# The delta rule's masked scores divided among three engines, in a new walk

**Profile.** One profiled execution on the slowest core, in us unless ns is written; L12 is line 12 of the kernel. 1 busy time (PEld: TensorE's weight loads), 2 busy tenths in 40 slices (PEclk: granted clock), 3 DMA queues, 4 the chain that ended last, 5 costly groups with the idle time before them and its releaser, 6 DMA issues.

```text
span 1007.5 us, 22013 instructions
## 1 busy us (share of the span) xinstructions
PE 934.0 (93%) x7958; PEld 595.9 (59%) x7958; DVE 742.4 (74%) x2882; ACT 648.8 (64%) x1477; POOL 336.2 (33%) x720
## 2 busy tenths in 40 slices
PE   6988999998986889999999999999977989999996
PEld 3867675644433456667776746565334555777665
DVE  2555879899999976867564887878999996766416
ACT  5489989886542325579888857766432356777764
POOL 3866333634122012645233313041420022442122
PEclk9799999999987879999999999999987999999998
...
GB/s 310 171 1 1 2 1 11 43 80 6 113 119 75 44 74 12 44 11 22 1 12 9 3 1 1 63 22 122 88 105 66 67 23 10 11 11 1 11 1 32
DMA packets 77692, 45.44 MB, mean 45 GB/s; under 512 B 53008, under 2 KB 68880, under 8 KB 77328
## 3 DMA queue, kind: packets, MB, share of 16 engines
...
## 4 chain that ended last, share of the span: by engine, by line
PE 58%; DVE 26%; ACT 8%; POOL 4%; issue 3%; DMA 1%; SPq 0%; POOLq 0%; ACTq 0%; DVEq 0%
PE psum L1103 7%; PE psum L560 5%; DVE sol_t L1595 4%; DVE pool L1590 4%; PE psum L922 4%; PE psum L996 4%; PE psum L1093 4%; PE psum L861 3%; DVE pool L1533 3%; ACT pool L1825 3%; PE psum L1087 2%; PE psum L1089 2%; PE psum L833 2%; PE psum L835 2%; PE psum L569 2%
## 5 line engine op out<-in xcount | busy, mean ns | idle before, releaser
L1811 ACT ACTIVATE pool<-psum 128x512 f32<-128x512 f32 x144 | 83.3, 595 | 60.0 <-PE psum L922 24.4
L1825 ACT ACTIVATE pool<-pool,small 128x128 f32<-128x128 f32 x224 | 92.0, 488 | 36.6 <-POOL small L2192 36.5
L2187 POOL TENSOR_SCALAR small<-small 128x4 f32<-128x4 f32 x88 | 23.6, 268 | 248.7 <-DVE small L1175 246.4
L922 PE MATMUL psum<-pool,firw 128*32 128x512 f32 (+7 forms) x960 | 105.5, 585 | 0.0
L560 PE MATMUL psum<-sb_const,pool 128*128 128x128 f32 x672 | 99.7, 284 | 4.3 <-ACT pool L1892 1.4
L560 PEld LDWEIGHTS psum<-sb_const,pool 128*128 128x128 f32 x672 | 79.2, 146 | 33.6 <-issue 21.9
L2190 POOL TENSOR_TENSOR small<-small,minus_half 128x4 f32<-128x4 f32 x88 | 92.7, 1053 | 7.3
L996 PE MATMUL psum<-pool,sb_l1a 128*128 128x512 f32 x192 | 91.0, 627 | 0.0
L1103 PEld LDWEIGHTS psum<-sb_l1f,pool 128*128 128x128 f32 x640 | 77.6, 192 | 12.5 <-issue 10.8
L1103 PE MATMUL psum<-sb_l1f,pool 128*128 128x128 f32 x640 | 82.9, 278 | 0.0
L1406 DVE TENSOR_TENSOR pool<-pool,psum 128x512 f32<-128x512 f32 x80 | 52.7, 681 | 38.0 <-ACT pool L2097 20.8
...
## 6 DMA issues: line engine op xcount, KB each, us to landing
...
```

The costliest lines, as they stand in the source:

```text
L922: m = e.matmul(b4(f.ap)[32 * c:32 * c + 32, :, 4 * kg:], firw[:, col, :], vsh[:, c, :, 0:P - 4 * kg], start=n == 0, stop=n == len(kgs) - 1)
L1811: e.activation(slot(g, i), f.ap, ACT.Copy).then_inc(f.emptied, 1)
L1825: m = e.activation(dst[:, part(b)], src[:, part(b)], ACT.Identity, bias=v["nm"][:, b:b + 1], scale=v["r"][:, b:b + 1])
```

**Timings so far.**

- time, median of 3 runs: 1006.45 us (1005.59 to 1011.67)
- profiled execution: 1009.33 us, span 1007.5 us
- TensorE (PE) busy: 934.0 us, 93%
- VectorE (DVE) busy: 742.4 us, 74%
- ScalarE (ACT) busy: 648.8 us, 64%
- GpSimd (POOL) busy: 336.2 us, 33%
- chain that ended last, by engine: PE 58%, DVE 26%, ACT 8%, POOL 4%

**Computes.**

```python
q, k = _l2norm(q), _l2norm(k)
A = einsum('bhncd,bhned->bhnce', kb, k)            # inside each chunk of 32
T = eye + tril(A, -1)
inv = solve_triangular(T, eye, lower=True, unit_diagonal=True)
u, w = inv @ v, inv @ kb
def step(S, xs):                                   # over the chunks of a sequence
    q_i, k_i, u_i, w_i = xs
    att = where(strict_upper, 0.0, q_i @ k_i.T)    # the masked scores
    u_adj = u_i - w_i @ S
    o = q_i @ S + att @ u_adj
    S = S + k_i.T @ u_adj
    return S, o
```

**Change tried.** Before, VectorE reads each head's scores from PSUM, multiplies them by the mask and writes them to pool, one operation per head. After, it does so for heads 2 and 3 only. Heads 0 and 1 are copied from PSUM to their slots by ScalarE, which frees the banks, and GpSimd then multiplies both slots by the mask in place. The product b_o waits for GpSimd's semaphore too. The walk is replaced by another order of the same 1,799 steps (of the list, its first line is shown on either side).

```diff
 ORDER = """
-a_y/0 a_y/1 a_load/0 s_a a_ga/0 a_ga/1 a_s0/0 a_km/0 a_km/1 a_kt/0 a_s0/1 a_err/0 a_kt/1 a_dots/0 a_y/2 a_y/3 a_err/1
+a_y/0 s_a a_ga/0 a_s0/0 a_y/1 a_km/0 a_kt/0 a_err/0 a_ga/1 a_s0/1 a_km/1 a_dots/0 a_y/2 a_y/3 a_kt/1 a_err/1 a_c/0
...
@@ tensor @@
         def b_o(g, k):
             o.wait_ge(sem("u_scaled"), g + 1)
             got("b_at", g, "h3")
+            o.wait_ge(sem("scores_masked"), g + 1)
             f = begin("b_o", g)
@@ vector @@
         def b_at(g, k):
-            for h in range(NH):
+            for h in range(NH // 2, NH):
                 f = full("b_at", g, f"h{h}")
                 e.tensor_tensor(b4(slot(g, 8 + h)), b4(f.ap), rep_b(up), ALU.mult).then_inc(f.emptied, 1)
@@ scalar @@
+        def b_at(g, k):
+            for h in range(NH // 2):
+                f = full("b_at", g, f"h{h}")
+                e.activation(slot(g, 8 + h), f.ap, ACT.Copy).then_inc(f.emptied, 1)
@@ gpsimd @@
+        def b_at(g, k):
+            settle()
+            for h in range(NH // 2):
+                f = fill("b_at", g, f"h{h}")
+                o.wait_ge(f.emptied, f.n)
+                m = e.tensor_tensor(b4(slot(g, 8 + h)), b4(slot(g, 8 + h)), rep_b(up), ALU.mult)
+            m.then_inc(*mark("scores_masked", g + 1))
```

More of the change, by code:

```diff
@@ L94 @@
-g_b1/3 f_mu/5 f_hid.5/4 f_e.5/4 f_lg/6 f_d.0/4 g_d.1/3 g_h.4/3 g_d.2/3 g_b2/3 f_lt/6 f_d.1-2/4 g_d.3/3 f_d.3-4/4
-g_wd/3 f_cnt/5 f_gl/5 f_mu/6 g_b3.0/3 g_h.5/3 f_d.5/4 g_b3.1/3 f_out/4 f_hid.2/7 f_hid.0-2/5 f_gw/5 g_b4/3 f_na/4
-b_tr/4 f_cnt/6 f_gl/6 f_e.0/5 f_hid.3-4/7 f_hid.3/5 f_e.1-2/5 g_b5/3 b_v/4 b_vs/4 b_sh/4 b_ez/4 g_d.4-5/3 g_e0/3
-f_e.3/5 g_e1/3 f_hid.4/5 f_e.4/5 f_hid.5/5 f_e.5/5 f_lg/7 f_gw/6 b_k/4 g_b6/3 f_lt/7 g_h.6/3 f_e.0/6 g_h.7-8/3
-f_d.0-1/5 f_e.1/6 b_ks/4 f_e.2/6 g_d.6/3 b_k2/4 f_mu/7 b_q/4 b_qs/4 b_q2/4 f_e.3-5/6 f_d.2-4/5 g_na/2 f_d.5/5 f_d.0/6
@@ L99 @@
-g_d.7/3 f_d.1-2/6 f_out/5 g_h.9/3 b_ss/4 g_out/1 g_d.8/3 f_cnt/7 f_na/5 f_d.3-5/6 g_b7/3 b_qn/4 b_gg/4 g_d.9/3 g_e2/3
-g_e3/3 b_tr/5 f_gl/7 b_fir.0/4 g_out/2 b_q/5 b_vT/4 b_v/5 b_vs/5 f_out/6 g_st/3 b_k/5 b_fir.1-2/4 f_gw/7 f_na/6
-b_fir.3/4 b_sh/5 b_tr/6 b_ez/5 f_e.0-3/7 b_ks/5 b_q/6 b_kk/4 b_v/6 f_d.0-2/7 f_hid.5/7 f_e.4-5/7 b_k/6 b_ag/4 b_qs/5
-f_d.3-5/7 f_out/7 b_sol/4 b_x.0-1/4 b_q2/5 b_k2/5 b_x.2-4/4 b_vs/6 b_x.5-7/4 b_ks/6 b_fir.0/5 b_x.8/4 b_k2/6 b_sh/6
-b_ez/6 b_x.9-24/4 b_qs/6 b_q2/6 b_x.25-28/4 b_ss/5 b_fir.1/5 b_ss/6 b_x.29/4 f_na/7 g_na/3 b_vT/5 g_out/3 b_x.30-36/4
@@ L104 @@
-b_qn/5 b_x.37-38/4 b_qn/6 b_x.39/4 b_gg/5 b_x.40-42/4 b_vT/6 b_fir.2-3/5 b_kk/5 b_ag/5 b_fir.0/6 b_x.43-61/4 b_xo/4
-b_rs/4 b_tr/7 b_v/7 b_q/7 b_k/7 b_qs/7 b_q2/7 b_sol/5 b_x.0-5/5 b_gg/6 b_xt/4 b_x.6/5 b_ks/7 b_x.7/5 b_vs/7 b_x.8-16/5
-b_fir.1-3/6 b_k2/7 b_x.17-18/5 b_kk/6 b_x.19-20/5 b_rl/4 b_u.0/4 b_x.21-25/5 b_p.0/4 b_ss/7 b_x.26-33/5 b_u.1/4 b_sh/7
-b_ez/7 b_x.34-40/5 b_fir.0/7 b_p.1/4 b_x.41-44/5 b_qn/7 b_x.45/5 b_ag/6 b_x.46/5 b_u.2/4 b_x.47-51/5 b_sol/6 b_x.0/6
-b_x.52/5 b_x.1-2/6 b_x.53/5 b_x.3/6 b_x.54/5 b_x.4-5/6 b_x.55/5 b_x.6/6 b_x.56/5 b_x.7/6 b_x.57/5 b_x.8/6 b_x.58/5
@@ L109 @@
-b_x.9-10/6 b_x.59/5 b_x.11/6 b_x.60-61/5 b_fir.1/7 b_x.12/6 b_xo/5 b_rs/5 b_x.13-14/6 b_xt/5 b_x.15-19/6 b_rl/5
-b_p.2/4 b_vT/7 b_x.20-23/6 b_gg/7 b_x.24-27/6 b_fir.2-3/7 b_u.3/4 b_x.28-30/6 b_kk/7 b_x.31-35/6 b_at/4 b_x.36/6
-b_us/4 b_x.37-40/6 b_u.0/5 b_x.41-43/6 b_o/4 b_x.44-47/6 b_p.0/5 b_x.48/6 b_oT/4 b_x.49/6 b_ag/7 b_u.1/5 b_x.50/6
-b_sol/7 b_x.0/7 b_x.51/6 b_x.1-2/7 b_x.52/6 b_x.3/7 b_x.53/6 b_x.4/7 b_p.1/5 b_x.5/7 b_x.54/6 b_x.6/7 b_x.55/6
-b_x.7-10/7 b_x.56/6 b_x.11/7 b_x.57/6 b_x.12/7 b_x.58/6 b_x.13/7 b_x.59/6 b_x.14/7 b_x.60/6 b_x.15-16/7 b_x.61/6
@@ L114 @@
-b_x.17/7 b_xo/6 b_oF/4 b_x.18-21/7 b_rs/6 b_x.22-25/7 b_u.2/5 b_x.26-30/7 b_r.0/4 b_p.2/5 b_x.31/7 b_xt/6 b_rl/6
-b_x.32-34/7 b_at/5 b_x.35/7 b_u.3/5 b_x.36-41/7 b_r.1/4 b_x.42/7 b_us/5 b_x.43-44/7 b_u.0/6 b_o/5 b_x.45-48/7 b_p.0/6
-b_x.49-52/7 b_u.1/6 b_x.53/7 b_oT/5 b_x.54-55/7 b_lg/4 b_p.1/6 b_x.56-59/7 b_lt/4 b_x.60/7 b_oF/5 b_x.61/7 b_xo/7
-b_w/4 b_mx.0/4 b_rs/7 b_u.2/6 b_xt/7 b_mx.1-3/4 b_ac/4 b_rl/7 b_r.0/5 b_p.2/6 b_ms/4 b_at/6 b_r.1/5 b_u.0/7 b_u.3/6
-b_lg/5 b_on/4 b_us/6 b_lt/5 b_p.0/7 b_w/5 b_nF/4 b_o/6 b_u.1/7 b_wo/4 y_k/4 b_p.1/7 b_mx.0/5 b_oT/6 b_u.2/7 y_v/4
@@ L119 @@
-b_mx.1/5 b_na/4 b_p.2/7 b_oF/6 b_mx.2-3/5 y_tr/4 b_ac/5 b_u.3/7 b_at/7 y_q/4 b_r.0/6 b_us/7 b_ms/5 y_sc/4 y_ex/4
-b_r.1/6 y_pT/4 b_o/7 b_lg/6 b_on/5 b_nF/5 b_oT/7 b_lt/6 y_pv/4 b_oF/7 b_w/6 y_na/4 b_mx.0-1/6 y_k/5 b_mx.2/6 b_r.0/7
-b_mx.3/6 b_ac/6 b_ms/6 b_wo/5 b_on/6 b_r.1/7 g_tr/4 y_k/6 y_v/5 y_v/6 b_nF/6 b_lg/7 g_h.0-1/4 g_b0/4 b_wo/6 b_na/5
-y_tr/5 g_h.2/4 g_d.0/4 b_lt/7 g_b1/4 y_q/5 g_h.3/4 g_d.1/4 b_na/6 g_lg/4 g_wd/4 y_sc/5 b_w/7 b_mx.0/7 y_ex/5 g_b2/4
-g_h.4/4 g_d.2/4 g_h.5/4 b_mx.1-2/7 g_d.3/4 y_pT/5 g_b3.0/4 y_tr/6 b_mx.3/7 g_b3.1/4 y_q/6 b_ac/7 b_ms/7 g_b4/4 y_sc/6
@@ L124 @@
-y_ex/6 b_on/7 y_pv/5 g_d.4/4 g_h.6/4 g_d.5/4 g_h.7-8/4 g_b5/4 y_k/7 b_nF/7 g_e0/4 g_d.6-8/4 b_wo/7 y_v/7 y_na/5 g_tr/5
-y_pT/6 g_b6/4 b_na/7 g_b0/5 y_pv/6 g_h.9/4 g_h.0-1/5 g_b1/5 y_tr/7 y_na/6 g_h.2/5 g_d.0/5 g_h.3/5 g_d.1/5 g_h.4/5
-y_q/7 g_b2/5 g_tr/6 g_d.2/5 y_sc/7 y_ex/7 g_lg/5 g_d.9/4 g_b3.0/5 g_wd/5 g_b0/6 y_pT/7 g_h.0/6 y_pv/7 g_b7/4 g_h.5/5
-g_e1/4 g_d.3/5 g_h.6/5 g_e2/4 y_na/7 g_d.4/5 g_h.7/5 g_d.5/5 g_e3/4 g_st/4 g_d.6/5 g_e0/5 g_e1/5 g_tr/7 g_b3.1/5
-g_b4/5 g_b0/7 g_b1/6 g_h.1-2/6 g_h.0/7 g_b1/7 g_h.1-2/7 g_h.8/5 g_na/4 g_b2/6 g_b2/7 g_lg/6 g_d.0/6 g_h.3/6 g_d.0/7
@@ L129 @@
-g_h.3/7 g_d.1/7 g_d.1/6 g_b3.0/6 g_d.2-3/7 g_h.4-5/7 g_b3.1/6 g_b4/6 g_b5/5 g_b6/5 g_b3.0-1/7 g_b4/7 g_wd/6 g_d.2-3/6
-g_h.4-5/6 g_h.6/7 g_h.6/6 g_d.4/6 g_b5/6 g_b5/7 g_h.7/6 g_d.7-8/5 g_d.5/6 g_h.9/5 g_d.6/6 g_h.8-9/6 g_b7/5 g_e2/5
-g_lg/7 g_wd/7 g_d.7-8/6 g_b6/6 g_b6/7 g_d.9/5 g_d.9/6 g_e3/5 g_st/5 g_b7/6 g_e2/6 g_e0/6 g_e1/6 g_e3/6 g_na/5 g_out/4
-g_out/5 g_d.4/7 g_e0/7 g_d.5/7 g_e1/7 g_h.7/7 g_d.6/7 g_h.8-9/7 g_st/6 g_b7/7 g_e2/7 g_d.7-9/7 g_e3/7 g_na/6 g_st/7
-g_na/7 g_out/6 g_out/7
+a_y/0 s_a a_ga/0 a_s0/0 a_y/1 a_km/0 a_kt/0 a_err/0 a_ga/1 a_s0/1 a_km/1 a_dots/0 a_y/2 a_y/3 a_kt/1 a_err/1 a_c/0
@@ new lines @@
+a_s0/2 a_ga/2 a_ga/3 c_v/0 c_v/1 a_dots/1 a_s1/0 a_y/6 a_s0/3 s_m s_x a_km/2 a_out/0 c_v/2 a_km/3 a_kt/2 a_kt/3 a_y/7
+a_c/1 a_s0/6 a_err/2 a_err/3 a_s0/7 a_dots/2 s_f a_s1/1 a_na/0 a_load/0 s_b1 a_out/1 a_dots/3 x_tr/0 a_ga/6 a_ga/7
+c_v/3 x_q/0 c_v/6 c_v/7 x_v/0 a_na/1 a_c/2 x_sc/0 a_s1/2 x_tr/1 s_b2 x_q/1 x_ex/0 a_out/2 x_v/1 x_sc/1 x_pT/0 x_ex/1
+a_km/6 a_km/7 x_pv/0 a_na/2 a_c/3 x_pT/1 x_na/0 s_y a_s1/3 a_kt/6 x_pv/1 s_g1 x_hF/0 x_tr/2 a_err/6 a_kt/7 c_q/0
+a_dots/6 x_na/1 x_q/2 a_err/7 c_sc/0 c_ex/0 x_hF/1 s_g2 x_v/2 x_sc/2 a_out/3 c_pT/0 x_ex/2 a_na/3 c_q/1 c_pv/0
@@ new lines @@
+a_dots/7 a_c/6 c_na/0 x_pT/2 x_tr/3 c_sc/1 c_hF/0 c_w1/0 c_ex/1 a_s1/6 x_pv/2 c_ft/0 x_q/3 s_g3 c_pT/1 a_c/7 x_na/2
+x_sc/3 c_fa/0 s_g4 x_hF/2 a_s1/7 x_ex/3 a_out/6 a_out/7 x_v/3 c_nb/0 c_q/2 a_na/6 c_pv/1 x_pT/3 c_sc/2 f_tr/0 a_na/7
+f_lg/0 x_pv/3 c_ex/2 x_tr/6 x_tr/7 f_lt/0 f_mu/0 c_na/1 f_hid.0/0 x_na/3 x_q/6 f_hid.1-4/0 x_hF/3 f_cnt/0 f_hid.5/0
+c_hF/1 f_gl/0 x_q/7 x_sc/6 c_pT/2 c_q/3 c_w1/1 x_sc/7 x_ex/6 c_sc/3 f_gw/0 c_ft/1 c_pv/2 c_ex/3 f_e.0-2/0 x_v/6
+f_e.3-4/0 f_d.0/0 c_fa/1 c_pT/3 f_e.5/0 x_v/7 c_na/2 x_ex/7 c_pv/3 f_d.1-5/0 f_out/0 c_nb/1 x_pT/6 x_pT/7 f_tr/1
@@ new lines @@
+c_na/3 x_pv/6 f_lg/1 f_lt/1 f_na/0 c_hF/2 c_hF/3 x_pv/7 f_mu/1 b_tr/0 x_na/6 f_hid.0/1 c_w1/2 x_hF/6 f_hid.1-2/1
+f_cnt/1 b_k/0 x_na/7 c_q/6 b_v/0 f_gl/1 c_ft/2 c_w1/3 f_hid.3-5/1 x_hF/7 b_q/0 b_ks/0 b_k2/0 f_gw/1 c_q/7 f_e.0-2/1
+c_sc/6 b_vs/0 b_sh/0 c_fa/2 b_ez/0 c_sc/7 b_qs/0 b_q2/0 f_d.0-2/1 c_ex/6 b_ss/0 f_e.3-5/1 c_ft/3 c_nb/2 b_vT/0
+f_d.3-5/1 f_out/1 c_pT/6 f_tr/2 c_ex/7 b_fir.0/0 c_pv/6 b_qn/0 b_gg/0 f_lg/2 c_fa/3 c_na/6 b_fir.1-2/0 f_na/1 c_pT/7
+f_lt/2 f_mu/2 f_hid.0-1/2 c_hF/6 b_tr/1 c_nb/3 c_pv/7 c_w1/6 b_v/1 f_tr/3 b_k/1 f_hid.2-3/2 c_ft/6 b_vs/1 f_cnt/2
@@ new lines @@
+b_sh/1 c_na/7 b_q/1 b_ks/1 f_lg/3 f_gl/2 c_fa/6 b_ez/1 b_qs/1 c_hF/7 b_fir.3/0 b_kk/0 b_ag/0 f_lt/3 f_gw/2 f_hid.0/3
+c_w1/7 f_e.0-1/2 f_hid.4-5/2 b_q2/1 b_sol/0 c_ft/7 f_e.2-3/2 f_d.0-1/2 f_e.4-5/2 b_x.0-6/0 f_d.2/2 b_k2/1 b_vT/1
+f_d.3-5/2 b_x.7-9/0 f_mu/3 b_x.10-11/0 c_nb/6 f_out/2 a_load/1 a_load/2 c_park/6 b_x.12-13/0 b_fir.0-1/1 f_hid.1/3
+f_cnt/3 c_fa/7 b_x.14-15/0 f_gl/3 b_x.16-18/0 b_fir.2/1 b_x.19-21/0 f_hid.2-3/3 f_na/2 b_x.22/0 f_hid.4/3 b_ss/1
+f_gw/3 b_tr/2 b_x.23-25/0 b_qn/1 b_x.26-27/0 b_gg/1 b_k/2 b_x.28/0 b_v/2 b_x.29-30/0 f_hid.5/3 b_vs/2 b_sh/2
@@ new lines @@
+b_x.31-43/0 b_fir.3/1 b_kk/1 b_ag/1 b_x.44/0 b_sol/1 b_x.45/0 f_e.0-3/3 b_q/2 b_x.46-49/0 f_d.0/3 f_e.4-5/3
+b_x.50-51/0 f_d.1-2/3 b_x.52/0 c_nb/7 b_x.53/0 b_ks/2 b_k2/2 b_x.54/0 f_d.3/3 b_x.55-57/0 b_ez/2 b_fir.0/2 b_qs/2
+b_q2/2 c_park/7 f_d.4/3 b_x.58/0 f_d.5/3 f_out/3 b_x.59-60/0 f_na/3 b_x.61/0 b_vT/2 b_xo/0 b_x.0-7/1 b_fir.1-2/2
+b_x.8-12/1 b_tr/3 b_x.13-20/1 b_rs/0 b_x.21-24/1 b_ss/2 b_rl/0 b_v/3 b_qn/2 b_x.25-26/1 b_vs/3 b_gg/2 b_x.27-28/1
+b_q/3 b_x.29/1 b_fir.3/2 b_xt/0 b_u.0/0 b_sh/3 b_x.30-31/1 b_kk/2 b_ag/2 b_x.32-33/1 b_p.0/0 b_x.34-40/1 b_u.1/0
```

71 lines of the change are left out of this document (69 added, 2 removed).

**Predicted.** Where the delta rule ends, TensorE was said not to be the limit, with VectorE busy 91.40 of 100 us from 700 to 800 us. Sum: 1006.45 - 4.5 + 1.5 = 1003.5 us, range 995 to 1010.

**Outcome.** The edit cost 0.98% of the run time.

The kernel after takes 1018.88 us (median of 6 runs, 1014.24 to 1023.11), the kernel before 1007.87 us beside it (6 runs, 1005.59 to 1011.67). The ratio is 1.0098, with a 95% interval of 1.0075 to 1.012: slower by about 10 us (the medians lie 11.0 us apart). The profiled execution took 1016.24 us, its span is 1014.4 us.

The account below looks back on a forecast made before the run.

Parts of the forecast that it names:

- 8.96 us of masks: Masks of groups 1, 5, 6 and three of group 4 on the chain; half, about 4.5 us, should go.
- GpSimd was said to have room: From 700 to 800 us GpSimd is busy 20.21 of 100 us; its masks would add 20.2 us over eight groups.
- a longer way to the product: Scores to product: 3.7 us where VectorE took 2.7; group 4's next product may wait; 1.5 us taken back in all.
- the rival in which GpSimd's masks queue behind its power operations: Late groups' attention product held up 3 us each, losing 8 to 12 us, ending about 1011 us; no separate chance given.
- The new walk stood at nothing in the sum: Order of steps across the kernel: most shift by a few places, no row prices it; zero, only widening the range.

**Why the prediction was wrong.**

The main cause of the slowdown is the new walk, the other order of the same steps: with all masks left on VectorE it made the kernel 11.6 us slower by itself (ratio 1.0115), as much as the whole change within the noise (1.0098). The second cause is GpSimd: its long masks stretch VectorE's operations, so that dividing the masks cost 4.8 us in the walk of before (1.0048) and gained nothing clear in the new one. Forecast were 1003.5 us within 995 to 1010; measured were 1018.88 us, so the time, the range and the direction missed.

- **The path was said to hold 8.96 us of masks, half of which, about 4.5 us, would go.** The direction was right and the term too small. The chain that ended last holds 11.95 us of masks: those of group 0, at 317.36 us, had been left out, and one of group 4's was cut off, so half is 6.0 us. With the masks divided in the walk of before, and GpSimd left with 4 of 128 columns to mask, the kernel took 1002.75 us, 5.5 us less than before (0.9945). In the new walk the same kernel stands 0.75% under the one with all masks on VectorE (1.0040 and 1.0115).
- **GpSimd was said to have room, so that its masks cost only a longer way to the product, 1.5 us.** This step failed. In the walk of before the length of GpSimd's masks costs 10.4 us (1.0048 against 0.9945 with 4 columns), in the new walk 5.8 us (1.0098 against 1.0040). What was not in the sum: while GpSimd multiplies 128x512 in SBUF, VectorE operations with two operands in SBUF are held up. With the masks cut to 4 columns, the same VectorE operations were busy 732.8 us instead of 742.3 in the walk of before, and 734.2 instead of 741.0 in the new one. Steps of the solve that take 0.29 us took 1.24 us, and the scaling of u 1.77 us for 0.68. VectorE operations that read PSUM for one operand kept their time: two masks of the kernel after took 1.28 us together from 790.15 us on, though GpSimd's began at 790.70. The Trainium skill, in "SBUF — State Buffer", section "Who interferes with whom", says that a VectorE instruction with two SBUF inputs contends with a GpSimd instruction that reads SBUF, over a port pair that is locked exclusively. The trace agrees: with two GpSimd masks from 338.54 to 341.13 us, the VectorE step that began at 340.04 ended at 341.27, just after them. So a quiet engine was read as a free one. In the trace of before the same thing stands: an addition that takes 0.69 us took 1.35 us (at 358.56 us) when GpSimd summed paths beside it.
- **The longer way from scores to product, the 1.5 us themselves, and the rival in which GpSimd's masks queue behind its power operations and hold up the product by 3 us in each late group (1011 us).** It happened in one group and not in each. With the division alone, in the walk of before, GpSimd's power operation of group 6 ran until 815.10 us and its masks until 818.63; the product waited 1.0 us for them, and began 2.9 us later than before, of which 1.7 us had been lost before the power operation began. No other product waited for GpSimd's masks there, and none in the kernel after. That the division alone came near the rival's time (1013.4 us) is luck: the loss goes with VectorE's stretched operations, 9.5 us in all, and with one wait of 1.0 us.
- **The new walk stood at nothing in the sum, since its steps shift by a few places.** This step failed worst: 11.6 us. The shift is indeed small (half of the steps move by at most 3 places, the mean is 6.4), but it is enough to change when VectorE gets its inputs. Steps 195 to 451, exchanged alone, cost 9.0 us (1.0089), steps 0 to 194 nothing that can be measured (1.0009), steps 452 to 729 3.5 us (1.0035), the rest 5.1 us (1.0051). Where the largest part goes shows between 250 and 290 us: TensorE, 19.62 of 20 us busy before from 250 to 270, is busy 16.99; its products for the first layer's experts end late and come onto the chain that ended last; the step that waits for them begins at 277.97 us for 270.50 before; and VectorE waits 2.8 and 2.2 us where it had no wait over 0.2 us. The granted clock also falls to the lower level there (1.2 of 2.4 GHz; 0.85 and 0.81 in two stretches of 10 us), but that is the smaller part. Two kernels with the new walk have the same instructions up to the first mask. The way there from an operation near 117 us is 5.6 us longer than before in the one whose clock fell (0.66 from 260 to 270 us), and 3.6 us longer in the one whose clock did not: about 2 us for the fall. And over this whole way the granted clock is 0.98 before and after alike, since before it falls from 290 to 300 us (0.66). These are single traces, and no run sets the clock.
- **The chances.** Slower by over 1% had 0.04. No rival of the prediction had the change of the whole order in it, and none the stretching of VectorE's operations. Both losses lay outside what the rows about the masks could show.

What stays open: which of the moved steps between 195 and 451 open the gap on TensorE, what the new order loses from step 452 on, whether the three pieces of the walk really cost more apart (1.62%) than together (1.15%), and why the clock fell near 260 us in some traces and not in another of the same order.
